# Selective scan: the sum over states made of accumulating PE transposes, turned back for the gate, with the skip term scaled by ACT

## The edit

Each product of a step is turned by four 128x128 PE transposes that accumulate in PSUM, in place of one matmul with the identity. The bank so holds the sum turned by blocks. ACT copies a finished bank to SBUF (`keep_y`), PE turns its four blocks back into the same bank (`turn_y`), and the gate waits for that, two steps later in the block than before. The skip term is xc scaled by D on ACT (`skip`), which is turned into the bank as its first term. The diagonal matrices of D are no longer loaded (`taps` shrinks from 5 to 4 matrices for each block).

```diff
-        taps = sb("taps", [P, 2, NJ, 5, P])
-        small = sb("small", [P, 2, NJ, 2])
+        taps = sb("taps", [P, 2, NJ, 4, P])
+        small = sb("small", [P, 2, NJ, 3])
...
+        xd = sb("xd", [P, L])
+        yt = sb("yt", [P, LT, P])
...
                     if s == 0:
                         if NJ * i + j >= 2:
                             pe.wait_ge(y_gated, NJ * i + j - 1)
-                        pe.matmul(bank, taps[:, i % 2, j, 4, :], xc[:, i % 2, j, :], start=True, stop=False)
+                        pe.wait_ge(xd_ready, NJ * i + j + 1)
+                        for t in range(LT):
+                            pe.matmul(bank[:, t * P:(t + 1) * P], xd[:, t * P:(t + 1) * P], ident[:],
+                                      start=(t == 0), stop=False, is_transpose=True, skip_group_check=True)
                     pe.wait_ge(p_ready, n + 1)
                     for e in range(NP):
-                        mm = pe.matmul(bank, ident[:], h[:, n % HB, e, :], start=False, stop=(s == NG - 1 and e == NP - 1))
+                        for t in range(LT):
+                            mm = pe.matmul(bank[:, t * P:(t + 1) * P], h[:, n % HB, e, t * P:(t + 1) * P], ident[:],
+                                           start=False, stop=(s == NG - 1 and e == NP - 1), is_transpose=True,
+                                           skip_group_check=True)
                     mm.then_inc(summed, 1)
+
+                def turn_y(jj):
+                    pe.wait_ge(y_kept, jj + 1)
+                    for t in range(LT):
+                        mm = pe.transpose(psy[:, jj % 2, t * P:(t + 1) * P], yt[:, t, :], ident[:])
+                    mm.then_inc(y_turned, 1)
...
+                        if q % NG == 4 and NJ * i + q // NG >= 1:
+                            turn_y(NJ * i + q // NG - 1)
                         state_sum(i, q)
+                turn_y(NU * NJ - 1)
...
+                def keep_y(jj):
+                    act.wait_ge(summed, NG * (jj + 1))
+                    if jj >= 1:
+                        act.wait_ge(y_turned, jj)
+                    act.copy(yt[:], psy[:, jj % 2, :].rearrange("p (t c) -> p t c", t=LT)).then_inc(y_kept, 1)
+
+                def skip(jj):
+                    i, j = divmod(jj, NJ)
+                    act.wait_ge(xc_ready, i + 1)
+                    if jj >= 1:
+                        act.wait_ge(summed, NG * (jj - 1) + 1)
+                    act.activation(xd[:], xc[:, i % 2, j, :], ACT.Copy, scale=small[:, i % 2, j, 2:3]).then_inc(xd_ready, 1)
...
+                skip(0)
                 for i in range(NU):
                     for q in range(QN):
                         decay(i, q)
...
+                        if q % NG == 3 and NJ * i + q // NG >= 1:
+                            keep_y(NJ * i + q // NG - 1)
+                        if q % NG == 5 and NJ * i + q // NG + 1 < NU * NJ:
+                            skip(NJ * i + q // NG + 1)
+                keep_y(NU * NJ - 1)
...
                 def gate(i, j):
                     u = i % 2
-                    dve.wait_ge(summed, QN * i + NG * (j + 1))
+                    dve.wait_ge(y_turned, NJ * i + j + 1)
...
-                        if q % NG == 3 and n >= NG:
+                        if q % NG == 5 and n >= NG:
                             gate((n // NG - 1) // NJ, (n // NG - 1) % NJ)
```

More of the change, by code:

```diff
@@ L93, in mamba_stage @@
         summed = sem("summed")
+        xd_ready = sem("xd_ready")
+        y_kept = sem("y_kept")
+        y_turned = sem("y_turned")
         y_gated = sem("y_gated")
@@ L3444, in laid_out @@
         "dt_w": both(lambda p: i[p + "dt_proj_w"].T), "out_w": both(lambda p: k_tiles(i[p + "out_proj_w"].T)),
-        "small": both(lambda p: channels(np.stack([i[p + "conv_b"], i[p + "dt_proj_b"]], 1))),
-        "taps": both(lambda p: diagonals(np.concatenate([i[p + "conv_w"], i[p + "D"][:, None]], 1))),
+        "small": both(lambda p: channels(np.stack([i[p + "conv_b"], i[p + "dt_proj_b"], i[p + "D"]], 1))),
+        "taps": both(lambda p: diagonals(i[p + "conv_w"])),
         "a_log": both(lambda p: channels(i[p + "A_log"])), "gb": rows("L0_attn_ln_gamma", "L0_attn_ln_beta"),
```

## The program it belongs to

```python
xz = x @ in_proj_w.T
xi, z = jnp.split(xz, 2, axis=-1)
xc = _silu(conv_b + sum(xp[:, k:k + l, :] * conv_w[:, k] for k in range(D_CONV)))
dbl = xc @ x_proj_w.T
dt = softplus(dbl[..., :DT_RANK] @ dt_proj_w.T + dt_proj_b)
dA = jnp.exp(dt[..., None] * A)
dBu = (dt * xc)[..., None] * Bm[:, :, None, :]
def step(h, inp):
    dA_t, dBu_t, C_t = inp
    h = dA_t * h + dBu_t
    return (h, jnp.einsum('bdn,bn->bd', h, C_t))
_, ys = lax.scan(step, h0, (dA, dBu, Cm))     # over time
y = (ys + xc * D) * _silu(z)
return y @ out_proj_w.T
```

## The kernel as it stood

| What | Value |
|---|---|
| median of the runs | 2740.56 us |
| the profiled execution, its span | 2736.9 us |
| seven windows of 100 us, from 160 to 860 us: PE busy | 91.31 to 93.90 us each |
| the same windows: DVE busy | 90.23 to 92.96 us each |
| the same windows: POOL busy | 86.09 to 88.98 us each |
| the same windows: ACT busy | 58.96 to 65.10 us each |
| the same windows: granted TensorE clock | 0.97 to 1.00 |

### One profiled run, no edit

How to read it: one execution, slowest core, us unless ns; L and a number is a source line. 1 busy time by engine, 2 the same in 40 slices (tenths; PEclk the granted TensorE clock), 3 DMA queues, 4 the chain that set the end, 5 groups by cost and what they waited for, 6 DMA issues and landing times. The chain is left out here.

```text
span 2736.9 us, 47239 instructions
## 1 busy us (share of the span) xinstructions
PE 2434.9 (89%) x18594; PEld 1480.4 (54%) x18594; DVE 1752.7 (64%) x3198; ACT 1356.3 (50%) x2386; POOL 1150.0 (42%) x612
## 2 busy tenths in 40 slices
PE   5989899999997779999998799999979898788899
PEld 2334334344343334454545588999945555577557
DVE  2799989998899956787777541111236656566533
ACT  4566565665656346767675431111246666232331
POOL 2788989988898913433343301222220000200030
PEclk8999999999999999999999999999989999999999
DMA  5030230311304063444344234555320000200030
GB/s 221 1 131 36 88 137 4 123 64 76 124 9 161 0 180 68 94 85 94 77 79 107 59 130 179 176 188 176 125 75 1 1 1 1 87 15 2 1 110 31
DMA packets 126109, 227.21 MB, mean 83 GB/s; under 512 B 7905, under 2 KB 97505, under 8 KB 109761
## 3 DMA queue, kind: packets, MB, share of 16 engines
q1 hardware_dynamic: 122144, 213.95, 25.0%
q0 software_dynamic: 3744, 10.23, 1.0%
HBM read 201.74 MB, written 22.41 MB: 82 GB/s over the span
## 5 line engine op out<-in xcount | busy, mean ns | idle before, releaser
L208 POOL TENSOR_TENSOR m_h<-m_h,m_bc 128x1024 f32<-128x1024 f32 x256 | 612.1, 2410 | 81.2 <-DVE m_h L521 81.2
L521 DVE TENSOR_TENSOR_SCAN m_h<-m_da,m_h 128x1024 f32<-128x1024 f32 x256 | 578.1, 2275 | 39.8 <-ACT m_da L411 39.7
L281 PE MATMUL m_psy<-m_h,m_ident 128*128 128x512 f32 x1024 | 493.9, 615 | 23.1 <-POOL m_h L208 23.1
L411 ACT ACTIVATE m_da<-x_rows,m_a_neg 128x511 f32<-128x511 f32 x512 | 330.6, 680 | 157.7 <-DVE m_h L521 154.3
L940 POOL TENSOR_SCALAR c_pr<-c_pr,c_share 128x512 f32<-128x512 f32 x128 | 200.0, 1563 | 366.8 <-DVE c_share L1222 366.8
L281 PEld LDWEIGHTS m_psy<-m_h,m_ident 128*128 128x128 f32 x1024 | 196.4, 196 | 288.3 <-issue 234.2
L508 DVE TENSOR_TENSOR m_h<-m_dtx,m_bc 128x1024 f32<-128x1024 f32 x192 | 231.8, 1208 | 28.7 <-PE m_psy L281 22.7
L227 PE MATMUL m_rot<-early_ctx,early_w 128*128 128x512 f32 x240 | 127.3, 656 | 70.2 <-ACT m_gz L387 51.3
L1105 ACT ACTIVATE c_pr<-c_pr,c_low 128x512 f32<-128x512 f32 x256 | 180.9, 707 | 2.9 <-DVE c_low L1214 2.7
L986 PE MATMUL c_psS<-c_kT,c_qT 64*128 64x512 f32 x512 | 146.8, 650 | 31.9 <-DVE c_low L1214 28.1
L1111 ACT ACTIVATE c_pr<-c_pr,c_share 128x512 f32<-128x512 f32 x128 | 92.3, 721 | 160.8 <-DVE c_share L1222 160.4
(11 more groups left out here) (396 smaller groups left out, 3989.1 us busy)
## 6 DMA issues: line engine op xcount, KB each, us to landing
m_bc<-bc_dram SPq DMA_DIRECT2D x32, 2048.0 KB, 7.5
e_up<-in_up SPq DMA_DIRECT2D x39, 1024.0 KB, 5.1
c_vr<-v_dram SPq DMA_DIRECT2D x128, 256.0 KB, 5.0
v_dram<-c_stage SPq DMA_DIRECT2D x32, 256.0 KB, 2.2
e_down<-in_down SPq DMA_DIRECT2D x8, 1024.0 KB, 13.0
e_down<-y_dram SPq DMA_DIRECT2D x8, 512.0 KB, 7.5
h_w<-in_w SPq DMA_DIRECT2D x2, 2048.0 KB, 14.1
m_taps<-in_taps SPq DMA_DIRECT2D x1, 2560.0 KB, 12.1
```

Of the source, the lines that this page charges most:

```text
L208: pool.tensor_tensor(hq, hq, bc[:, 1, NP * s:NP * (s + 1), :], ALU.mult).then_inc(p_ready, 1)
L281: mm = pe.matmul(bank, ident[:], h[:, n % HB, e, :], start=False, stop=(s == NG - 1 and e == NP - 1))
L411: ins = act.activation(da[:, n % 2, e, at:at + L - 1], dt[:, u, j, at:at + L - 1], ACT.Exp, scale=a_neg[:, u, j, NP * s + e:NP * s + e + 1])
L521: dve.tensor_tensor_scan(flat, decay, flat, 0.0, ALU.mult, ALU.add).then_inc(scanned, 1)
```

## Measured

Change in run time: +3.0%.

The kernel after took 2823.55 us, the median of four runs (2819.24 to 2826.53), beside 2743.17 us for the kernel before on the same chip. The ratio is 1.0295, 95% interval 1.028 to 1.031. The forecast was 2698 us and faster.

A forecast was written before the change was run, and what follows sets the result against it. PE, DVE and POOL were taken as nearly full in the scan stage, DVE with the most work that nothing removes. Recovered waits of 29 + 17 = 46 us, less some 4, gave 42 us, so 2698 us, range 2676 to 2722.

The forecast's parts named there:

- the list of DVE's waits: DVE in the scan stage: waits for free h, the output projection and decays give back up to 46 us.
- ACT's bursts: ACT's new work beside its bursts, with the copy and turn in the tail, costs some 4 us.
- The size of PE's saving: PE's sums: eight transposes take 0.9 to 1.2 us against 1.75 a step, freeing 140 to 220 us over 256 steps.
- What PE's saving is worth: DVE's path: 29 + 17 = 46 us of waits come back, 42 us after some 4 us for ACT and tail.
- late projections at seven unit ends: Unit ends: ACT waits 2.46 us for a projection, the scan 3.58 us for ACT; up to 17 us come back.
- The way to the slower side: ACT waits at keep_y for PE, delaying decays: 40 us land on scans, 22 return, about 2758 us; slower 0.07.

## Looking back

### Why the prediction was wrong

**What set the time: the gate's new wait.** Each block has eight steps, 0 to 7, with one scan of DVE in each; DVE multiplies a finished sum by the gate after scan 5 of the next block. With the change DVE waited 143.9 us at the gate, against 6.7 before, and that outweighs all that came back. With the gate moved from after scan 5 to after scan 7 of the block, and nothing else altered, the wait was 7.3 us and the kernel took 2709.28 us in place of 2823.55. With PE's turn moved from step 4 to step 2 and the gate left alone it took 2710.78 us.

**The step that failed: the list of DVE's waits held only those that the kernel before already had.** The prediction summed what would come back from waits for free buffers, for decays and for the output, and took 4 us off for ACT's bursts and for the copy and turn in the tail. For the 31 other blocks it put the turn at nothing but PE's time, and never asked when it could run. The gate before waited for a sum four steps old and stood behind no later work of PE. The new one, after scan 5, waits for an instruction that stands at step 4 in PE's order, behind matmuls into `rot`, the one PSUM bank that the projections and the convolution of the next unit share. ACT empties `rot` at its step 7, after a decay that scan 5 itself releases. For the gate at 329.07 us of the profiled execution after, that loop through three engines took decay 1.30 + copy 0.58 + convolution 1.96 + turn 0.60 us one after another, 4.47 us of waiting. Other gates waited in the same way behind an output projection (4.53 us, gate at 358.53 us) or a dt projection (5.21 us, gate at 392.23 us). The longest waits, 7.04 us, came another way: at the gate at 299.26 us ACT emptied `rot` late because it had first waited 3.28 us for a product of POOL, and scan 5 had no part in it.

In all, 27 gates waited 135.6 us, 5.0 us each. In the last unit (a unit is four blocks, one direction of one sequence), where PE has no projections and convolutions of a next unit, the gates in the blocks waited 0.43, 0.89, 0.47 and 0 us. From 160 to 860 us PE waited 29.1 us before convolutions and 27.7 us before dt projections for ACT to empty `rot`; in the kernel before it waited for neither. The kernel before with matmuls as they were, but with its gate after scan 5 and tied to the same place in PE's order, took 2912.82 us against 2745.3: the tie makes a stall without any of the new work, though part of that one is PE's heavier sums.

The Trainium skill's page "PSUM — Partial Sum Buffer", section "Engine vs sequencer instructions", has ScalarE's, VectorE's and GpSimdE's queues as strict FIFO and TensorE's matmuls in program order. The trace agrees: the copy that the turn needed ended at 314.33 us, but the turn ran only at 328.43, behind the convolution at 326.64.

**The size of PE's saving was right.** Eight transposes were put at 0.9 to 1.2 us against 1.75 us for four matmul records. A group of eight shows 1.04 us in the timeline, and the sums' busy time fell from 493.9 to 324.1 us, 170 us less, inside the 140 to 220 forecast.

**What PE's saving is worth was about right in its sum, and in part by luck.** The forecast was 46 us of recovered waits, 42 net. In the kernel after, the wait for decays fell from 39.8 to 7.8 us and that for free buffers from 28.7 to 6.1, but a DVE that stalls gives the others time to catch up: in the kernel before with the tied gate, where PE is no lighter, the wait for decays fell to 5.4 us as well. With the gate moved, where no such stall helps, the kernel took 36 us less than the kernel before (2745.3 - 2709.28). There the wait for free buffers fell to 4.0 us and that for the output from 14.4 to 11.2, 27.9 us together, where 29 were forecast. The other 17 us were to come from late projections at seven unit ends. The scans' waits there fell from 22.2 to 14.2 us, 8.0 us; the rest of the fall of the wait for decays (39.8 to 22.3 us in all) came at other places. Against it stands a term that the sum did not have: the wait of the softplus rose from 1.2 to 12.6 us and its busy time from 17.3 to 24.1.

**The way to the slower side was named with the wrong cause.** It had ACT stuck at its copy of the sum, and decays late. ACT waited 19.6 us for that copy's sum in all, and the scans' wait for decays fell, with the gate moved too (22.3 us against 39.8). Without the copy and the turning back the kernel took 2711.28 us, no better than with them and the gate moved, so this work lies in slack.

**The lower clock is not the cause.** From 160 to 860 us the granted clock was 0.98 before and 0.84 after. With the gate moved it was 0.85, and the kernel was faster than before all the same. The lower clock did lengthen some of the waits: at the gate at 392.23 us, after PE had waited 2.90 us, the clock stood at 0.50, and the dt projection took 2.04 us and the turn 1.11, in place of 1.12 (at 384.06 us) and 0.60 (at 328.43 us) at the full clock. That is some 1.4 of the 5.21 us.

### What to carry to other kernels

When a result is sent through two more engines before it is used, write down where each new instruction stands in its engine's order and what the instruction just ahead of it waits for; follow that until it ends, and see whether it comes back to the engine that will wait. Here 0.60 us of PE work cost 5.0 us each time (135.6 us over 27 waits), because the matmuls ahead of it waited for a bank that ACT emptied late, often behind an instruction that the waiting engine's own last scan had released. A lag that the orders build in (here PE's matmuls of step 4 wait for a copy at ACT's step 7) is harmless until something with a shorter lead is put into the same order, and moving either end by two steps was enough.

### What the runs showed of the hardware that was not expected

**The granted clock fell.** Mean over 160 to 860 us, in this order: before, after, after with the gate moved, and before with its gate tied to PE's order, which has no transposes (PE busy, PEld busy, DVE busy, ACT busy, POOL busy, clock, DMA share, GB/s).

```profile
160.00:860.00 700.00, 649.19 (x1524) 283.11 (x1524) 639.09 (x396) 438.91 (x614) 615.95 (x272) 0.98 0.22 86
```

```profile
160.00:860.00 700.00, 519.17 (x2238) 334.21 (x2239) 575.55 (x357) 419.42 (x598) 560.84 (x247) 0.84 0.20 75
```

```profile
160.00:860.00 700.00, 568.63 (x2560) 372.02 (x2558) 672.72 (x417) 482.57 (x685) 642.88 (x285) 0.85 0.23 88
```

```profile
160.00:860.00 700.00, 580.16 (x1259) 248.96 (x1258) 530.13 (x324) 362.21 (x504) 508.28 (x225) 0.91 0.18 67
```

The clock is a mix of its two levels: in the kernel after it stood at 0.50 (1.2 GHz) from 398 to 402 us and at 1.00 (2.4 GHz) from 409 to 413 us, with PE busy throughout both stretches. With the gate moved PE was still idle for 131 of the 700 us, and the kernel was faster than before.

The clock also rose where PE ran transposes alone. From 992 to 1037 us of the kernel after it ran nothing else, and the granted clock went from 0.50 (1008 to 1011.5 us) to 1.00 (1014 to 1016 us). Eight transposes took 1.97 us at the one and 1.09 at the other:

```profile
1010.61 1.97 PE L290 MATMUL m_psy<-m_ident,m_h 128*128 128x128 f32 x8 [0.35 <-POOL m_h L213]
...
1013.90 1.09 PE L290 MATMUL m_psy<-m_ident,m_h 128*128 128x128 f32 x8 [0.79 <-POOL m_h L213]
```

Without transposes, but with more idle time of PE than before, the clock was 0.91. Why it is 0.85 with the gate moved, at nearly the same busy time of PE, no run here shows.

**The softplus on DVE and POOL's multiplies shut each other out.** In the kernel after, a unit's softplus (DVE L524) began 0.72 us into a multiply of POOL, and the next multiply of POOL began while it ran:

```profile
413.94 2.34 POOL L213 TENSOR_TENSOR m_h<-m_h,m_bc 128x1024 f32<-128x1024 f32 x1 [0.45 <-DVE m_h L560]
414.66 3.76 DVE L524 SCALAR_TENSOR_TENSOR x_rows<-x_rows,m_xi 128x2048 f32<-128x2048 f32 x1 [0.81 <-ACT m_xi L398]
...
416.24 4.40 POOL L194 TENSOR_TENSOR m_h<-m_dtx_sb,m_bc 128x1024 f32<-128x1024 f32 x1
```

An earlier one, at 286.60 us, began just ahead of POOL and took 2.29 us; POOL's multiply at 286.70 then took 4.41 in place of 2.35. The one that comes second is longer by about what the first has left: 1.62 us were left of POOL's at 414.66, and 3.76 - 2.29 = 1.47. The Trainium skill's page "SBUF — State Buffer", section "SBUF: two separate sides", says that a DVE instruction with two SBUF inputs and a GpSimd instruction that reads SBUF share a pair of ports as an exclusive lock; the trace agrees. With the gate moved, the softplus averaged 3.44 us in place of 2.47 before, 6.8 us over seven of them: a small part of the gain is lost there.
